# A third probability buffer and weight shifts on ScalarE in a causal cross attention; first attention and ternary network in one program

**Trace summary.** One profiled execution on the slowest core, in us unless ns is written; L12 is line 12 of the kernel. 1 busy time (PEld: TensorE's weight loads), 2 busy tenths in 40 slices (PEclk: granted clock), 3 DMA queues, 4 the chain that ended last, 5 costly groups with the idle time before them and its releaser, 6 DMA issues. The chain is left out here.

```text
span 902.6 us, 17026 instructions
## 1 busy us (share of the span) xinstructions
PE 827.0 (92%) x5694; PEld 701.2 (78%) x5694; DVE 704.9 (78%) x1150; ACT 572.8 (63%) x1388; POOL 506.3 (56%) x425
## 2 busy tenths in 40 slices
PE   4899999999999778789999999999999998789798
PEld 3788888888888656677888888888888887667687
DVE  6867767767777788678888888888898885799633
ACT  5665665666665355557777767777777764666532
POOL 4677577577575300347666667676767765556100
PEclk9999999999999789899999999999999998899999
DMA  8210110110100000101001010101010000300001
GB/s 283 104 47 1 46 46 0 46 46 0 46 13 2 0 1 1 59 0 55 6 0 58 0 58 0 58 0 58 0 58 0 13 1 1 104 1 2 1 1 47
DMA packets 9272, 28.56 MB, mean 32 GB/s; under 512 B 1520, under 2 KB 6192, under 8 KB 7056
## 3 DMA queue, kind: packets, MB, share of 16 engines
q1 hardware_dynamic: 9232, 28.04, 8.9%
HBM read 26.98 MB, written 1.05 MB: 31 GB/s over the span
## 5 line engine op out<-in xcount | busy, mean ns | idle before, releaser
L156 PE MATMUL bank_pair<-xT_hi,a_w_hi 128*128 128x512 f32 x256 | 110.9, 433 | 1.5 <-DVE xT_lo L147 1.5
L156 PE MATMUL bank_pair<-xT_lo,a_w_hi 128*128 128x512 f32 x256 | 102.3, 400 | 0.0
L156 PE MATMUL bank_pair<-xT_hi,a_w_lo 128*128 128x512 f32 x256 | 102.0, 399 | 0.0
L156 PE MATMUL bank_pair<-a_w_hi,xT_hi 128*128 128x256 f32 (+1 forms) x256 | 92.4, 361 | 6.5 <-POOL a_w_lo L1178 3.7
L1197 POOL TENSOR_TENSOR a_swapped<-a_swapped,rope 128x512 f32<-128x512 f32 x64 | 88.5, 1404 | 10.3 <-ACT a_swapped L1271 10.3
L453 POOL TENSOR_TENSOR a_swapped<-a_swapped,rope 128x512 f32<-128x512 f32 x32 | 49.9, 1560 | 66.2 <-ACT a_swapped L559 66.2
L156 PE MATMUL bank_pair<-a_w_hi,xT_lo 128*128 128x256 f32 (+1 forms) x256 | 86.2, 337 | 0.0
L156 PE MATMUL bank_pair<-a_w_lo,xT_hi 128*128 128x256 f32 (+1 forms) x256 | 86.1, 336 | 0.0
L558 ACT ACTIVATE a_swapped<-bank_pair 32x512 f32<-32x512 f32 x32 | 18.9, 591 | 65.8 <-PE bank_pair L156 60.3
L528 ACT ACTIVATE og<-bank_pair,a_nmax 128x128 f32<-128x128 f32 x128 | 45.1, 378 | 23.0 <-DVE a_nmax L617 23.0
L156 PEld LDWEIGHTS bank_pair<-xT_hi,a_w_hi 128*128 128x128 f32 x256 | 49.1, 192 | 12.5 <-DVE a_qT L1392 4.4
(11 more groups left out here) (271 smaller groups left out, 2666.6 us busy)
## 6 DMA issues: line engine op xcount, KB each, us to landing
slot_w_raw<-in_w SPq DMA_DIRECT2D x8, 1280.0 KB, 5.5
a_w_raw<-in_w SPq DMA_DIRECT2D x7, 1024.0 KB, 4.8
x_ffn_w<-in_ffn_w SPq DMA_DIRECT2D x2, 1024.0 KB, 9.3
x<-in_x SPq DMA_DIRECT2D x2, 512.0 KB, 5.9
a_w_raw<-in_w SPq DMA_DIRECT2D x2, 512.0 KB, 8.1
ctx<-in_ctx SPq DMA_DIRECT2D x1, 1024.0 KB, 16.1
out<-x SPq DMA_DIRECT2D x4, 256.0 KB, 2.9
f_gate_f<-in_ffn_gate SPq DMA_DIRECT2D x1, 704.0 KB, 3.9
```

The source lines that it names most:

```text
L156: last = pe.matmul(out, w, x, start=(kts[0] == 0 and i == 0), stop=(kts[-1] == KT - 1 and i == len(passes) - 1))
```

**Timings so far.**

| what | value |
|---|---|
| median of three runs | 902.17 us (901.68 to 902.66) |
| profiled execution | 904.4 us, span in the trace 902.6 us |
| TensorE busy | 827.0 us, 92% of the span |
| VectorE busy | 704.9 us, 78% |
| ScalarE busy | 572.8 us, 63% |
| GpSimd busy | 506.3 us, 56% |
| granted TensorE clock, mean | 0.972 |

**Reference program.**

```python
x = x + _L0_attn_ref(_layernorm(x), ...)     # 16 heads, causal softmax, two kinds of scores
x = x + _L0_xattn_ref(_layernorm(x), ctx, ctx)
#   score = sigmoid(einsum('bdn,bdm->bnm', Q, K) / sqrt(dk)); out = einsum('bvn,bnm->bvm', V, score)
x = x + _L0_ffn_ref(_layernorm(x), w1, w2)   # ternary: h = gelu(bitlinear(x, w1)); bitlinear(h, w2)
#   _act_quant:    s = 127 / max|x| of the row; round(x * s) / s
#   _weight_quant: s = 1 / mean|w|; clip(round(w * s), -1, 1) / s
x = x + _L1_attn_ref(_layernorm(x), ...)     # slot attention, 16 heads
x = x + _L1_xattn_ref(_layernorm(x), ctx, ctx)  # 16 heads of 16, causal softmax
x = x + _L1_ffn_ref(_layernorm(x), ...)      # W = (wq - 128) * scale; down(silu(gate(x)) * up(x))
```

**Patch.** Causal cross attention: a third probability buffer, with transposes and mixing one step later; the subtraction of the zero point moves from VectorE to ScalarE, earlier; GpSimd's low parts and the down weight's parts are cut into smaller pieces, and masked keys are made one group ahead of the values. First attention: the cross attention and ternary network become functions called at the end of the attention's instruction lists; two ternary passes move into the last head pair, the last low parts move from GpSimd to VectorE, the context copies move earlier, the last output projection stands among the first scores, and row rounding moves to ScalarE. Scratch of the second part lies in buffers of the first.

```diff
@@ semantic_attention
-            qk = [[[sb(f"{n}T{c}{e}", [128, HN]) for n in "qk"] for e in range(2)] for c in range(2)]
+            qk_odd = sb("qk_odd", [128, 4, HN])
+            qk = [[[sb(f"{n}T{e}", [128, HN]) for n in "qk"] for e in range(2)], [[qk_odd[:, 2 * e + i, :] for i in range(2)] for e in range(2)]]
+            pool_part, act_part, dve_part, pe_part = cross_and_ternary(st, {"qk": qk[0], "w_raw": w_raw, "qk_odd": qk_odd, "v": v[0], "swapped": swapped})
@@ gpsimd
-                        if attn:
+                        if attn and proj:
                             output_low(0)
...
+                        if attn and not proj:
+                            norm.pool(pool, 1, 0)
...
-                    over_three(pool, PAIRS, step)
-                    norm.pool(pool, 1, 0)
+                    over_three(pool, PAIRS, step, last=False)
+                    pool_part(pool)
@@ scalar (was after over_three)
                             copy_turned(0)
+                        if attn and not proj:
+                            for j in range(B // 2):
+                                act.wait_ge(ctx_turned, j + 1)
+                                act.activation(ctxT[:, :, j * 256:(j + 1) * 256],
+                                               banks[j][:, :].rearrange("p (k n) -> p k n", k=KT), ACT.Copy).then_inc(ctx_evac, 1)
@@ vector
-                        if attn and not proj:
-                            ternary(dve, 0, 0)
...
+                        if isinstance(p, int) and p == PAIRS - 1:
+                            ternary(dve, 0, c)
                         if attn and not proj:
                             hold(dve, added, p, 2, c - 2, 1)
                             norm.vector_stats(dve, 1, 0)
-                            ternary(dve, 0, 1)
+                            output_low(0)
+                            norm.vector_apply(dve, 1, 0)
+                            output_low(1)
                             ternary(dve, 0, 2)
-                            ternary(dve, 1, 0)
-                            norm.vector_apply(dve, 1, 0)
+                    def last_residual(j):
+                        step(PAIRS, 1, False, False, True, False, only=j)
+                        if j:
+                            dve.wait_ge(added, after(PAIRS, 2, -1, 1))
+                    dve_part(dve, last_residual)
@@ cross_and_ternary
-            SC, OO = banks[4:6], banks[6:8]
+            SC, OO = banks[0:2], banks[6:8]
+                def round_rows(half):                     # in act_part
+                    act.wait_ge(row_chain, 4 * half + 4)
+                    for b in range(half * HB, (half + 1) * HB):
+                        act.activation(x_round[:, b, :], norm.xn[:, b, :], ACT.Copy, scale=inv[:, b:b + 1], bias=MAGIC).then_inc(xrounded, 1)
+                for j in range(2):                        # in dve_part
+                    last_residual(j)
+                norm.vector_stats(dve, 1, 1)
+                ternary(dve, 1, 0)
+                norm.vector_apply(dve, 1, 1)
+                for b in range(HB):                       # in pe_part
+                    score(b)
+                    if b in (1, 2):
+                        last_output(b - 1)
@@ causal_cross_and_swiglu
-            probs = [sb(f"probs{i}", [128, 2 * GH, S]) for i in range(2)]
+            probs = [sb(f"probs{i}", [128, 2 * GH, S]) for i in range(3)]
@@ gpsimd
-                        pool.tensor_tensor(kept[f"{n}_lo"][:, :, :], kept[f"{n}_f"][:, :, :], kept[f"{n}_hi"][:, :, :].bitcast(F32),
-                                           ALU.subtract).then_inc(ffn1_lo_done, 1)
+                        for kt in range(KT):
+                            for cols in (slice(0, HID // 2), slice(HID // 2, HID)):
+                                pool.tensor_tensor(kept[f"{n}_lo"][:, kt, cols], kept[f"{n}_f"][:, kt, cols], kept[f"{n}_hi"][:, kt, cols].bitcast(F32),
+                                                   ALU.subtract).then_inc(ffn1_lo_done, 1)
@@ scalar (was on vector, at u in (5, 7))
+                    def shift_weights(i, n):
+                        act.wait_ge(ffn1_in, 32)
+                        act.activation(kept[f"{n}_f"][:, :, :], kept[f"{n}_f"][:, :, :].bitcast(I32), ACT.Copy, bias=-ZERO_POINT).then_inc(ffn1_shifted, 1)
                     copy_q(0)
                     copy_q(1)
+                    shift_weights(0, names[0])
                     for e in range(2):
                         copy_ogT(e)
                         output_high(e)
...
+                        if u == 2:
+                            shift_weights(1, names[1])
@@ vector
-                        if u >= 2:
-                            dve.wait_ge(turned, of(u - 2, 1))
-                        dve.tensor_tensor(probs[u % 2][:, :, :], sc[u % 2], gmax[u % 2][:, :].unsqueeze(2).to_broadcast([128, 2 * GH, S]),
+                        if u >= 3:
+                            dve.wait_ge(turned, of(u - 3, 1))
+                        dve.tensor_tensor(probs[u % 3][:, :, :], sc[u % 2], gmax[u % 2][:, :].unsqueeze(2).to_broadcast([128, 2 * GH, S]),
                                           ALU.subtract).then_inc(shifted, 1)
@@ tensor
+                        if u >= 3:
+                            mix(u - 3)
                         if u >= 2:
-                            mix(u - 2)
-                        if u:
-                            turn(u - 1)
+                            turn(u - 2)
```

More of the change, by code:

```diff
@@ L594, in step @@
                             copy_v(1)
[L595 to L599, removed]
+                    over_three(act, PAIRS, step, last=False)
                     act.activation(q_scale[:, :], logit[:, :], ACT.Sigmoid)
+                    act_part(act)
                 @block.vector
@@ L610, in _, with step @@
                     norm.vector_apply(dve, 0, 1)
-                    def step(p, c, proj, attn, tail, more):
+                    def step(p, c, proj, attn, tail, more, only=None):
                         def row_max(e):
@@ L652, in add_sine, with output_low @@
                             dve.tensor_tensor(dst[64:128, :], dst[64:128, :], swapped[1][64:128, :], ALU.add).then_inc(rotated, 1)
+                        def output_low(e):
+                            hold(dve, out_hi, p, 2, c - 1, e)
+                            dve.tensor_tensor(oT_lo[e][:, :], oT[e][:, :], oT_hi[e][:, :].bitcast(F32), ALU.subtract).then_inc(out_lo, 1)
                         def residual(j):
@@ L674, in step @@
                             add_sine(1)
-                        if tail:
+                        if tail and only in (None, 0):
                             residual(0)
@@ L683, in step @@
                             rotate(2)
-                        if tail:
+                        if tail and only in (None, 1):
                             residual(1)
@@ L828, in step, with last_output, cross_and_ternary @@
                             project_v(1)
-                    over_three(pe, PAIRS, step)
-        def cross_and_ternary(st):
+                    over_three(pe, PAIRS, step, last=False)
+                    def last_output(j):
+                        step(PAIRS, 1, False, False, True, False, only=j)
+                    pe_part(pe, last_output)
+        def cross_and_ternary(st, spare):
             sb = tensors(st, "x0_")
-            gates = [sb(f"gates{i}", [128, 2, 256]) for i in range(4)]
-            SC, OO = banks[4:6], banks[6:8]
+            gates = [spare["qk"][i // 2][i % 2][:, :].rearrange("p (k n) -> p k n", k=2) for i in range(4)]
+            SC, OO = banks[0:2], banks[6:8]
             scored = sem("x0_scored")
@@ L846, in cross_and_ternary @@
             h_amax, h_step, h_inv, h_back = (row(n) for n in ("h_amax", "h_step", "h_inv", "h_back"))
-            x_round = sb("x_round", [128, B, D])
+            x_round = spare["w_raw"][:, :].rearrange("p (b n) -> p b n", b=B)
             xqT = sb("xqT", [128, KT, N], BF16)
-            hidden = [sb(f"hidden{i}", [128, FF0]) for i in range(3)]
-            hqT = [sb(f"hqT{i}", [128, FF0 // 128, S], BF16) for i in range(2)]
+            hidden = [spare["qk_odd"][:, 2 * i:2 * i + 2, :].rearrange("p i n -> p (i n)") for i in range(2)] + [spare["v"][:, :, :].rearrange("p b n -> p (b n)")]
+            hqT = [t[:, :].bitcast(BF16).rearrange("p (k n) -> p k n", n=S) for t in spare["swapped"]]
             HH, YY, HT = [banks[0:2], banks[2:4]], banks[4:6], banks[6:8]
@@ new lines, in pool_part, with act_part, gate, copy_rows @@
+            def pool_part(pool):
+                norm.pool(pool, 1, 1)
+                norm.pool(pool, 2, 0)
+                norm.pool(pool, 2, 1)
+                norm.pool(pool, 3, 0)
+            def act_part(act):
+                def gate(b):
+                    act.wait_ge(scored, b + 1)
+                    if b >= HB:
+                        act.wait_ge(mixed, (b - HB) // 2 + 1)
```

(229 more changed lines are left out.)

263 lines of the change are left out of this document (34 added, 229 removed).

**Forecast.** VectorE was taken to set the pace in both stretches. From 902.2 us, 3.5 us (ternary) and 5.5 us (causal) were subtracted, giving 893.2 us; predicted 893 us, range 886 to 899.

**After the run.** The kernel needs nearly the same time, 0.4% less.

The changed kernel takes 899.33 us, the median of 20 runs (897.36 to 903.51), beside 903.01 us for the kernel before (898.58 to 906.08): a ratio of 0.996, 95% interval 0.9948 to 0.9972. That is 3.7 us, where 9 were forecast.

The account below looks back on a forecast made before the run.

Parts of the forecast that it names:

- the causal half: Causal cross attention: weight shifts off VectorE 5.2 us, shorter GpSimd subtractions 1.3 us, ScalarE's copies perhaps costing 1 us; gain about 5.5 us.
- the ternary half: First attention and ternary network: 6.4 us off VectorE's hand-over, about 3 us taken back; gain about 3.5 us.
- The relief by shorter GpSimd instructions: Causal cross attention: GpSimd's shorter subtractions should hold VectorE up less, perhaps 1.3 us.
- The 1 us set aside for ScalarE's first weight shift: Causal cross attention: the first shift on ScalarE sits ahead of the gated output's copies and may cost 1 us.
- the price of the weight shifts: Causal cross attention: VectorE loses 3.10 us for one shift, an estimated 1.0 and 1.1 us for others; 5.2 us.
- A third step: Causal cross attention: the third buffer alone removes little while VectorE has no wait.
- the 3.5 us net that the prediction had left of 6.4: Ternary hand-over: moved passes 2.5 us, row roundings 2.3 us, GpSimd wait 1.64 us; about 3 us taken back.
- the 1.64 us in which VectorE waited for GpSimd: Ternary hand-over: this wait goes, since GpSimd no longer has two subtractions ahead of it.
- Two terms: Ternary side: no cost counted for passes in the last head pair, nor behind the first hidden rounding, a VectorE procession.
- The strongest way to the other side: ScalarE's first shift holds up copies, TensorE idles into its lower clock, ternary gain lost: about 905 us; slower 0.09.

**Why the gain is 3.7 us and not 9.**

The direction was right and the size was not. The two halves of the change were also tried alone. By the ratios, the causal half (the last cross attention) gave 1.2 us where 5.5 were forecast, and the ternary half (the first attention with the ternary network) 1.4 us where 3.5 were.

**The main cause: the removed weight shifts were nearly half waiting, and the wait stayed.** A weight shift is the subtraction of the zero point from the gated network's weights, which the change moves from VectorE to ScalarE. The prediction took 5.2 us for them off VectorE in the causal stage (from the first row maximum to the last subtraction of one), 3.10 us of it for one weight shift read off its row. The stage became only 2.65 us shorter, from 64.30 to 61.65 us, and 1.5 us with the causal half alone, at a lower granted clock (0.94 against 0.99). The four weight shifts took 5.9 us on VectorE; with GpSimd's preparation of the same weights (high and low parts, scaling) left out of the kernel before, they took 3.4 us, and the one of 3.10 us took 0.96 us. The first of them, equal in shape, had stood at 0.88 us in the profile before: that difference was there to be read, and the prediction priced one of them at 3.1 us and estimated the other at 1.0 us without asking why.

**The wait belongs to GpSimd's work, not to the VectorE instruction that shows it.** Leaving that preparation out shortens the stage by 5.5 us before the change (64.30 to 58.79) and by 5.3 us after it (61.65 to 56.37), and the whole kernel by 5.5 and about 4.7 us. The change moved the weight shifts and left this cost as it was. It reappeared in the normalizations (8 of them, 5.2 to 7.3 us) and the residual additions (6 of them, 3.6 to 5.6 us). Against the profiles without the preparation, VectorE's weight shifts, normalizations and additions together were 5.3 us longer before the change (2.5, 1.9 and 0.9 us) and its normalizations and additions 6.0 us longer after it (3.1 and 2.9 us). With both kernels rid of GpSimd's preparation the change is worth 2.4 us in the stage, close to the 2.65 us that it won.

The Trainium skill, page "SBUF — State Buffer", section "Who interferes with whom", states that VectorE and GpSimd share a pair of ports to SBUF as an exclusive lock, wanted by VectorE's instructions with two SBUF inputs and by tensor_scalar in a two-port mode, and that the one that comes second blocks fully until the first ends. As to which instructions wait, the trace agrees: the addition with both inputs in SBUF takes from 0.42 to 3.07 us, while the multiplication ahead of it, with one input in PSUM, has a mean of 424 ns both before and after. As to how long, the measurement differs: that addition outlasted not only the GpSimd instruction that ran when it began, but the two products (masked keys) and the copy that followed on GpSimd as well.

**The relief by shorter GpSimd instructions, 1.3 us in the sum, was not there by itself.** The prediction expected VectorE to be held up less if GpSimd's subtractions are cut into pieces. With the cutting alone the kernel is 0.28% slower (0.12% to 0.45%): the wait left the second weight shift (3.10 to 0.88 us) for the additions (3.6 to 6.4 us), and GpSimd's busy time in the stage rose from 37.05 to 39.74 us. In the changed kernel the pieces are worth something: put together again, its ratio to the kernel before is 0.9994 (0.9977 to 1.0011) against 0.996 (0.9948 to 0.9972). At the same granted clock (0.94) the stage takes 63.69 us without the pieces and 62.77 us with them. Part of the rest is TensorE's clock (0.94 against 0.99 in the changed kernel, where the same stage with the pieces took 61.65 us), and the intervals barely miss each other, so that the size stays open.

**The 1 us set aside for ScalarE's first weight shift, ahead of the copies of the gated output, did not fall due.** It ran from 772.36 to 773.74 us and the copy behind it had to wait for TensorE until 775.02 us.

**The causal half as a whole**, 5.5 us in the sum, is worth 0.13% by itself (901.38 us beside 902.34, interval -0.01% to 0.28%), and its stage was then 1.5 us shorter. The steps that failed are the price of the weight shifts and the relief that was added on top. A third step was argued too quickly: that the third buffer removes little because VectorE has no wait. VectorE did have one, 2.1 us for TensorE ahead of the two additions that end the slot attention. In the kernel before, their output projection stands behind the first transposes, which wait 1.31 us for ScalarE; with the transposes one step later that wait is 0.7 to 0.9 us in all four profiles with the causal half in its new form, and 2.1 us in all four with the old form. The third buffer was not tried by itself, so what it is worth in time stays open.

**The ternary half**, 3.5 us in the sum, is worth 0.16% by itself (901.08 us beside 902.34, interval 0.01% to 0.31%), some 1.4 us. Means over the four profiles with this half in the old form and the four with the new one, from the starts of VectorE's instructions:

| stretch | old form | new form |
|---|---|---|
| first row maximum of the first attention to that of its last step | 252.57 us | 253.18 us |
| first normalization (its statistics) in that step to first hidden rounding | 37.80 us | 33.49 us |
| first hidden rounding to last addition of the network | 28.39 us | 29.24 us |

The border between the attention and the network gave 4.3 us, more than the 3.5 us net that the prediction had left of 6.4, though of the 1.64 us in which VectorE waited for GpSimd, and which were to go, 0.94 us stayed. Two terms were put at nothing. The attention ahead of the border is 0.6 us longer; the likely reason, not tried by itself, is the two ternary passes moved into its last head pair (one of them took 2.19 us beside a GpSimd subtraction, 1.22 us before), and the profiles of the old form alone spread over 1.8 us there. And the prediction took everything behind the first hidden rounding as set by VectorE alone. That stretch is 0.85 us longer: the row rounding, now on ScalarE, takes 1.71 us for four instructions, TensorE's transposes wait for them and the third gelu for TensorE, and VectorE waited 1.04 us for that gelu. In the profiles this leaves 2.85 us (4.31 - 0.61 - 0.85), in the times 1.4 us; why the times show less stays open, but their interval reaches from 0.1 to 2.8 us.

The strongest way to the other side, a kernel of about 905 us by a held-up ScalarE and an idle TensorE, did not come about. The time of 899.33 us lies just above the range of 886 to 899 us: both halves of the sum fell short, the causal one most.

**What to carry to other kernels.**

A duration in a profile can hold a wait. Where two instructions of one shape and operation differ (0.88 and 3.10 us), price the instruction at the shorter one and look at what runs on GpSimd beside the longer one; the rest is a cost of GpSimd's work, and taking away the instruction that shows it can hand it to the next VectorE instruction of the kind that GpSimd holds up. Where VectorE bounds a stage and GpSimd works beside it, time the stage once with GpSimd's work left out: here that showed 5.3 us, twice the 2.65 us by which the change shortened it.

**What the runs showed of the hardware that was not expected.**

GpSimd instructions that follow each other closely can hold VectorE through several of them: the addition at 808.97 us of the changed kernel began 0.45 us before GpSimd's scaling of the down weight ended, and lasted through three more GpSimd instructions (3.07 us); with the causal half alone the same addition took 3.06 us. Cutting a long instruction into pieces thus need not let VectorE in. It can, though: another addition of the same kernel ended while GpSimd went on, between two masked-key products that follow each other (timeline, 800 to 806 us).

```profile
801.48 2.25 POOL L238 TENSOR_TENSOR x_keys<-ctxT,head_rows 128x512 f32<-128x512 f32 x2
...
801.96 0.87 DVE L2084 TENSOR_TENSOR x<-x,x_mixed_n 128x256 f32<-128x256 f32 x1
```

It ended at 802.83 us, GpSimd's pair at 803.73 us. What decides between the two, no run here shows.

TensorE's clock does not always answer alike to what looks like the same wait. Shortly behind the last subtraction of a row maximum, TensorE waits 2.76 us for ScalarE, in the changed kernel and in the one with GpSimd's pieces put together again. In the changed kernel (timeline of TensorE, then the stretch of 2 us that holds these lines):

```profile
837.92 0.66 PE L2221 MATMUL bank_pair<-ident,x_mixedT 128*128 128x128 f32 x4 [2.76 <-ACT x_mixedT L1982]
...
839.26 1.09 PE L2195 MATMUL bank_pair<-ident,x_probs 128*128 128x128 f32 x8
```
```profile
838.20:840.20 2.00, 2.00 (x29) 1.41 (x28) 1.11 (x3) 1.97 (x4) 0.00 (x0) 1.00 0.04 8
```

With the pieces put together:

```profile
836.47 1.02 PE L2217 MATMUL bank_pair<-ident,x_mixedT 128*128 128x128 f32 x4 [2.76 <-ACT x_mixedT L1978]
...
838.43 1.84 PE L2191 MATMUL bank_pair<-ident,x_probs 128*128 128x128 f32 x8
```
```profile
836.80:838.80 2.00, 2.00 (x22) 1.25 (x21) 1.11 (x3) 1.97 (x4) 0.00 (x0) 0.50 0.03 8
```

The clock stayed at 2.4 GHz in the one and was at 1.2 GHz in the other, which made eight transposes 0.75 us longer. The eight first score products of the cross attention ahead of the ternary network took 3.44 us in the changed kernel and 1.99 us with that half alone, behind the same instructions and the same wait of 1.64 us, at a granted clock of 0.56 and of 1.00. Differences of 0.75 to 1.5 us between single profiles of this kernel can be no more than that.
